# Fused cross-attention and mixture-of-experts block: who copies pair 1 and who normalises pair 2 behind the first scores

## The edit

GpSimd normalises the rows of pair 2 (sequences 4 and 5) right after it has computed their rstd, and VectorE no longer does. ScalarE copies both banks of pair 1's q and k, four copies more than before, and VectorE none of them. VectorE's order behind the statistics of pair 2 becomes: four maxima of sequence 0, four maxima of sequence 1. The semaphores of the copies are counted by bank now (q_copied_0, q_copied_1, k_copied_0, k_copied_1) and no longer by engine; each wait keeps its bank and its count. The renamed waits are left out below.

```diff
@@ GpSimd
             normaliser(0, 4, 6, "mv1_ready", 6)
+            pool.wait_ge(S_("rstd1_ready"), 3)
+            pool.wait_ge(S_("x_T"), 1)
+            for t in (4, 5):
+                pool.tensor_scalar(xhat[:, t % 4, :], x_sb[:, t, :], mv[:, 0, t, 0:1], rstd[:, 0, t:t + 1],
+                                   ALU.subtract, ALU.mult).then_inc(S_("xhat_ready"), 1)
             pool.memset(v_sb[:, :, :, HD:VW], 1.0).then_inc(S_("v_ones"), 1)
             pool.dma_start(dn_w[:, :, :], down.rearrange("e i h -> i e h")).then_inc(ld["dn"], 16)
@@ ScalarE
-            def k_copy(p):
-                act.wait_ge(S_("k_proj_0"), p + 1)
+            def k_copy(p, t=0):
+                act.wait_ge(S_(f"k_proj_{t}"), p + 1)
                 for u in range(2):
-                    spread(k_f[:, 2 * u, pair(p)], K_BANK(p, 0)[:, 0:PN], u, first[:, 1 - u:2 - u], "k_by_act")
+                    spread(k_f[:, 2 * u + t, pair(p)], K_BANK(p, t)[:, 0:PN], u, first[:, 1 - u:2 - u], f"k_copied_{t}")
...
             context_copy(1)
-            q_copy(1)
+            q_copy(1, 0)
+            q_copy(1, 1)
             mT_copy(0)
-            k_copy(1)
+            k_copy(1, 0)
+            k_copy(1, 1)
             input_copy(2)
@@ VectorE
             pair_stats(2)
-            normalise_pair(2)
             for c in range(NC):
                 max_chunk(0, c)
-            q_copy(1)
-            k_copy(1)
             for c in range(NC):
                 max_chunk(1, c)
```

More of the change, by code:

```diff
@@ L345, in spread, with q_copy @@
                 act.activation(out_, in_, ACT.Identity, bias=bias, scale=mine[:, u:u + 1]).then_inc(S_(done), 1)
-            def k_copy(p):
-                act.wait_ge(S_("k_proj_0"), p + 1)
+            def k_copy(p, t=0):
+                act.wait_ge(S_(f"k_proj_{t}"), p + 1)
                 for u in range(2):
-                    spread(k_f[:, 2 * u, pair(p)], K_BANK(p, 0)[:, 0:PN], u, first[:, 1 - u:2 - u], "k_by_act")
-            def q_copy(p):
-                act.wait_ge(S_("q_proj_0"), p + 1)
+                    spread(k_f[:, 2 * u + t, pair(p)], K_BANK(p, t)[:, 0:PN], u, first[:, 1 - u:2 - u], f"k_copied_{t}")
+            def q_copy(p, t=0):
+                act.wait_ge(S_(f"q_proj_{t}"), p + 1)
                 for u in range(2):
-                    spread(q_f[:, 2 * u, pair(p)], Q_BANK(p, 0)[:, 0:PN], u, zero_col[:, :], "q_by_act")
+                    spread(q_f[:, 2 * u + t, pair(p)], Q_BANK(p, t)[:, 0:PN], u, zero_col[:, :], f"q_copied_{t}")
             def values(g):
@@ L569, in k_copy @@
                 for u in range(2):
-                    spread(k_f[:, 2 * u + 1, pair(p)], K_BANK(p, 1)[:, 0:PN], u, first[:, 1 - u:2 - u], "k_by_dve")
+                    spread(k_f[:, 2 * u + 1, pair(p)], K_BANK(p, 1)[:, 0:PN], u, first[:, 1 - u:2 - u], "k_copied_1")
             def q_copy(p):
@@ L574, in q_copy @@
                 for u in range(2):
-                    spread(q_f[:, 2 * u + 1, pair(p)], Q_BANK(p, 1)[:, 0:PN], u, zero_col[:, :], "q_by_dve")
+                    spread(q_f[:, 2 * u + 1, pair(p)], Q_BANK(p, 1)[:, 0:PN], u, zero_col[:, :], "q_copied_1")
             def merge(n):
@@ L817, in context_T @@
                 if p in (1, 2):
-                    pe.wait_ge(S_("k_by_dve"), 2 * p)
+                    pe.wait_ge(S_("k_copied_1"), 2 * p)
                 if p == 3:
@@ L827, in x_T @@
                 if p in (1, 2):
-                    pe.wait_ge(S_("k_by_act"), 2 * p)
+                    pe.wait_ge(S_("k_copied_0"), 2 * p)
                 if p == 3:
@@ L858, in q_proj @@
                 if p == 1:
-                    pe.wait_ge(S_("q_by_act"), 2)
-                    pe.wait_ge(S_("q_by_dve"), 2)
+                    pe.wait_ge(S_("q_copied_0"), 2)
+                    pe.wait_ge(S_("q_copied_1"), 2)
                 if p == 2:
@@ L875, in v_proj @@
                 if g == 0:
-                    pe.wait_ge(S_("q_by_act"), 4)
-                    pe.wait_ge(S_("q_by_dve"), 4)
+                    pe.wait_ge(S_("q_copied_0"), 4)
+                    pe.wait_ge(S_("q_copied_1"), 4)
                     pe.wait_ge(S_("mT_copied"), 1)
@@ L893, in scores @@
                     if s_js[0] == 0 and s % 2 == 0:
-                        for by in ("q_by_act", "q_by_dve", "k_by_act", "k_by_dve"):
+                        for by in ("q_copied_0", "q_copied_1", "k_copied_0", "k_copied_1"):
                             pe.wait_ge(S_(by), 2 * (s // 2 + 1))
@@ L934, in max_T @@
                 if b == 4:
-                    pe.wait_ge(S_("q_by_dve"), 8)
+                    pe.wait_ge(S_("q_copied_1"), 8)
                 if b == 5:
-                    pe.wait_ge(S_("k_by_dve"), 8)
+                    pe.wait_ge(S_("k_copied_1"), 8)
                 if b == 6:
@@ L1019, in values @@
                 if b == 2:
-                    pe.wait_ge(S_("q_by_act"), 8)
+                    pe.wait_ge(S_("q_copied_0"), 8)
                 if b == 3:
-                    pe.wait_ge(S_("k_by_act"), 8)
+                    pe.wait_ge(S_("k_copied_0"), 8)
                 if b > GT:
@@ L1142, in _ @@
                     pe.wait_ge(ld["wo"], 16)
-                    pe.wait_ge(S_("k_by_dve"), 6)
+                    pe.wait_ge(S_("k_copied_1"), 6)
                     for ic in range(HC):
@@ L1168, in _ @@
                     pe.wait_ge(ld["dnA"], 64)
-                    pe.wait_ge(S_("k_by_act"), 6)
-                    pe.wait_ge(S_("q_by_act"), 6)
-                    pe.wait_ge(S_("q_by_dve"), 6)
+                    pe.wait_ge(S_("k_copied_0"), 6)
+                    pe.wait_ge(S_("q_copied_0"), 6)
+                    pe.wait_ge(S_("q_copied_1"), 6)
                     lora_products(range(3))
```

## The computation

```python
# attention
xn = layernorm(x)
q = xn @ Wq.T
k, v = split(ctx @ Wkv.T)
scores = q . k / 4, causal
x = x + (softmax(scores) @ v) @ Wout.T
# experts: 8, the top 2 of the router are used, each weight with a LoRA term
xn = layernorm(x)
gates, h = split(xn @ (gate_up + 2 * A @ B))
out_e = (silu(gates) * h) @ (down + 2 * A @ B)
x = x + sum over the chosen experts of weight_e * out_e
```

## Baseline

| | before |
|---|---|
| median of three runs | 166.98 us (166.35 to 167.42) |
| profiled execution, its own time | 165.62 us |
| profiled execution, span of the core | 163.9 us |
| TensorE busy | 151.0 us, 92% of the span |
| VectorE busy | 105.4 us, 64% |
| ScalarE busy | 80.1 us, 49% |
| GpSimd busy | 53.7 us, 33% |
| TensorE's wait for the first maxima (DVE m_sb L594) | 1.7 us, once |
| TensorE's granted clock | 0.9 or more in all 40 slices |

### Its profile

How to read it: one execution, slowest core, us unless ns; L and a number is a source line. 1 busy time by engine, 2 the same in 40 slices (tenths; PEclk the granted TensorE clock), 3 DMA queues, 4 the chain that set the end, 5 groups by cost and what they waited for, 6 DMA issues and landing times.

```text
span 163.9 us, 3777 instructions
## 1 busy us (share of the span) xinstructions
PE 151.0 (92%) x1481; PEld 119.7 (73%) x1481; DVE 105.4 (64%) x224; ACT 80.1 (49%) x161; POOL 53.7 (33%) x93
## 2 busy tenths in 40 slices
PE   0598599999999999999999999999999999999991
PEld 0275366676786677777887887888888888888991
DVE  2757887695957664884459835884696348744443
ACT  1364247654675757766676452664463222222230
POOL 5271401245638575777773124351000000000000
PEclk9999999999999999999999999999999999999999
DMA  5999960000000000000000017600000873000003
GB/s 130 308 263 200 258 213 0 2 7 5 4 4 1 3 6 4 2 4 2 4 0 0 4 42 244 231 4 0 2 0 15 224 278 130 0 0 0 4 0 128
DMA packets 13041, 11.18 MB, mean 68 GB/s; under 512 B 6456, under 2 KB 10448, under 8 KB 13024
## 3 DMA queue, kind: packets, MB, share of 16 engines
q1 hardware_dynamic: 9584, 7.14, 16.4%
q0 software_dynamic: 544, 2.10, 4.5%
q10 hardware_dynamic: 2896, 1.70, 4.1%
HBM read 9.79 MB, written 1.08 MB: 66 GB/s over the span
## 4 chain that ended last, share of the span: by engine, by line
PE 77%; DVE 13%; issue 2%; DMA 2%; ACT 2%; POOL 1%; DVEq 0%; ACTq 0%
PE bank L804 37%; PE bank L1093 11%; PE bank L914 7%; DVE m_sb L594 4%; PE bank L1030 4%; PE bank L900 4%; PE bank L921 3%; DMA x_sb<-in_x 2%; PE bank L979 2%; DVE xhat L553 2%; PE bank L1011 1%; PE bank L833 1%; PE bank L885 1%; PE bank L990 1%; DVE up_w L587 1%
## 5 line engine op out<-in xcount | busy, mean ns | idle before, releaser
L295 POOL TENSOR_SCALAR_AFFINE_SELECT probsT<-probsT 128x512 f32<-128x512 f32 x32 | 19.8, 638 | 21.3 <-ACT probsT L391 21.3
L391 ACT ACTIVATE probsT<-bank 128x512 f32<-128x512 f32 x32 | 18.0, 590 | 17.3 <-PE bank L921 17.3
L804 PE MATMUL bank<-xT_hi,up_hi 128*128 128x512 f32 x64 | 26.1, 407 | 0.0
L594 DVE TENSOR_REDUCE m_sb<-bank 128x4 f32<-128x512 f32 x32 | 20.4, 683 | 8.7 <-PE bank L914 8.7
L804 PE MATMUL bank<-xT_hi,up_lo 128*128 128x512 f32 x64 | 25.3, 395 | 0.0
L804 PE MATMUL bank<-xT_lo,up_hi 128*128 128x512 f32 x64 | 25.3, 395 | 0.0
L318 ACT ACTIVATE h_hi<-h_f 128x512 fp32r<-128x512 f32 x16 | 10.1, 631 | 29.9 <-PE bank L1093 24.9
L677 DVE TENSOR_TENSOR h_lo<-h_f,h_hi 128x512 fp32r<-128x512 f32 x16 | 12.5, 780 | 10.1 <-ACT h_hi L318 10.1
L921 PE MATMUL bank<-q_f,k_f 32*128 32x128 f32 x256 | 18.6, 283 | 0.0
L1093 PE MATMUL bank<-dn_hi,h_hi 128*128 128x256 f32 x64 | 18.2, 285 | 0.1
L1093 PE MATMUL bank<-dn_hi,h_lo 128*128 128x256 f32 x64 | 17.9, 279 | 0.0
(11 more groups left out here) (137 smaller groups left out, 284.8 us busy)
## 6 DMA issues: line engine op xcount, KB each, us to landing
probsT<-weights SPq DMA_DIRECT2D x16, 256.0 KB, 5.3
x_sb<-in_x SPq DMA_DIRECT2D x4, 256.0 KB, 4.4
up_w<-in_L_ffn_gate_up_proj ACTq DMA_DIRECT2D x1, 1024.0 KB, 10.3
up_w<-in_L_ffn_gate_up_proj POOLq DMA_DIRECT2D x1, 1024.0 KB, 7.4
dn_w<-in_L_ffn_down_proj POOLq DMA_DIRECT2D x1, 1024.0 KB, 7.1
out<-x_sb SPq DMA_DIRECT2D x4, 256.0 KB, 2.2
ctx_sb<-in_ctx ACTq DMA_DIRECT2D x2, 128.0 KB, 5.6
wq_raw<-in_L_xattn_Wq ACTq DMA_DIRECT2D x1, 256.0 KB, 5.5
```

The lines of the kernel that those rows point to most:

```text
L295: pool.affine_select(out=ch, in_=ch, compare_op=ALU.is_ge, fill=0.0, base=0, pattern=[[0, 4], [1, P]], channel_multiplier=-1).then_inc(S_( ...
L391: act.activation(probsT[:, b % 2, 4 * j:4 * j + 4, :].rearrange("p h n -> p (h n)"), bank[2 + j % 2][:, :], ACT.Exp).then_inc(S_("exp_done ...
L594: dve.reduce_max(m_sb[:, b % 2, :].rearrange("p (u j t) -> p j u t", u=2, t=2)[:, c], S_BANK(b, c)[:, :].rearrange("p (u t n) -> p u t n", ...
L804: last = pe.matmul(out_, a, m, start=start and i == 0, stop=stop and i == len(pairs) - 1, **kw)
```

## A guess before measuring

The prediction took TensorE to be 92% busy over the span, but idle 1.7 us behind the first scores, waiting for VectorE's maxima. Sum: 166.98 - 1.7 + 0.1 + 0.1 = 165.5 us, range 164.9 to 166.6.

## On the chip

Change in run time: -0.92%.

| | before | after |
|---|---|---|
| median | 166.49 us (165.59 to 167.51, 13 runs) | 165.19 us (164.00 to 166.08, 13 runs) |
| ratio after / before | | 0.9908, 95% interval 0.9883 to 0.9932 |
| profiled execution, span | 163.9 us | 164.4 us |
| TensorE busy | 151.0 us | 151.3 us |
| VectorE busy | 105.4 us | 102.4 us |

The change makes the kernel faster by 0.92% (0.68 to 1.17%). The medians differ by 1.3 us; the ratio of 0.9908 is 1.5 us of 166.49, and its interval 1.1 to 2.0 us.

The account below looks back on a forecast made before the run.

Parts of the forecast that it names:

- The gain of 1.7 us at the transpose of the maxima: TensorE's transpose of the first maxima: released by the k projection at 18.7 us, it no longer idles, 1.7 us off.
- That most of it reaches the end: Dense TensorE chain behind the context transposes: most of the 1.7 us gain should reach the kernel's end.
- 0.1 us for the context transposes: TensorE's context transposes after the input transposes: they meet ScalarE's last k copy with nothing to spare, 0.1 us added.
- 0.1 us for the reload of the maxima through full DMA queues: Reload before the transposed scores: issued 1.4 us earlier into queues full of weights, may land late, 0.1 us added.
- GpSimd's normalisation: Pair 2 on GpSimd: two normalisations, even at 1277 ns each, end by 19.5 us, before their transposes at about 20.9.
- The strongest way to a slower kernel: GpSimd's normalisation over 2.3 us a sequence delays input transposes, down weights and reload of the maxima: about 167.6 us.
- ScalarE's extra copies: Pair 1's q and k: ScalarE pays four more copies at 0.51 us each, k ending at 21.5 us.

## Afterwards

### Why the prediction was right

The main cause of the outcome is one instruction order: the first four maxima on VectorE had stood behind the normalisation of pair 2, which itself waited for GpSimd; TensorE stood idle for 1.7 us until they came. Moving that normalisation behind the maxima, still on VectorE and with nothing else changed, took the wait away and gave a ratio of 0.9866 (0.9840 to 0.9893). The whole change gave 0.9903 (0.9871 to 0.9934) beside it on the same chip, and 0.9908 (0.9883 to 0.9932) in the first measurement.

- **The gain of 1.7 us at the transpose of the maxima.** The prediction read it from TensorE's wait between the end of the k projection and the maxima. The stretch from the start of the first scores to the start of the copy of the second maxima shrank from 12.71 to 11.00 us, 1.71 us. The forecast was worked out as the smaller of two times: the maxima's new end and the end of the k projection. In the changed kernel the four maxima took 2.48 us from 17.53 us on, ending at about 20.0, and the k projection at 20.07, so both were nearly equal and the k projection was the last by less than a tenth.
- **That most of it reaches the end.** The chain of the changed kernel stays 0.32 to 0.35 us ahead of that of before from 28 to 102 us although it started the first scores 1.39 us behind, so the whole 1.71 us is kept up to there. From the first scores to the last output stores, before took 145.64 us and two further profiles of the changed kernel 144.02 us each: 1.62 us reach the end.
- **0.1 us for the context transposes.** The prediction added it because they would just meet ScalarE's last k copy. This was zero: those copies ended at 22.47 us, while TensorE was still busy with the input transposes, from 22.25 to 22.9. The copies went at 0.47 to 0.48 us each, four in 1.89 us, and not at the 0.51 us assumed.
- **0.1 us for the reload of the maxima through full DMA queues.** The prediction has it going out 1.4 us earlier. It went out 4.36 us behind the start of the first scores against 6.05 before, so 1.69 us earlier. The cost was zero in five of six profiles with early maxima and 0.13 us in one, where one of the two loads landed 4.25 us behind its issue. As a mean the term was too large; as a risk it was real, since in four of the other five TensorE's usual gap of 0.42 us ahead of the transposed scores ended with this landing.
- **GpSimd's normalisation.** The prediction bounded it by GpSimd's subtraction of a weight slice, 1277 ns an instruction. It took 1219 ns: almost the bound, though it has half the elements of the subtraction it was bounded by. The prediction called it half the size but did not count on half the time, and it ended 1.5 us before it was needed. The strongest way to a slower kernel, over 2.3 us a sequence, was far off.
- **What the prediction took for part of the bargain.** It priced ScalarE's extra copies as a payment and never asked what they bought. They bought nothing that can be measured: with them alone the kernel ran at 1.0007 (0.9975 to 1.0040) of before, and VectorE spent the time they freed in waiting for the second scores, 2.32 us in place of 0.51.
- **The absolute time.** 165.5 us was forecast, 165.19 measured. The forecast started from three runs with a median of 166.98 us; over 13 runs before is 166.49. Against that the gain is 1.3 us by medians and 1.5 by the ratio of 0.9908, the forecast gain was 1.5, and the traced one is 1.71 in the stretch and 1.62 to the last stores, 0.97% of before and inside the measured 0.68 to 1.17%. That 1.5 was both forecast and measured is partly luck: the two terms of 0.1 us that brought 1.7 down to 1.5 were zero in the profiled change, and the 0.1 us that was lost arose between 102 and 117 us, where no term of the prediction stood. What it is made of stays open.

The profiled span alone would have misled: it was 0.5 us longer after the change. Upstream of the change 1.39 us were lost, 1.08 of them in the eight matmuls of pair 0's q projection, and 0.71 us behind it in one late return of the router's weights; the change touches neither, and its own 1.71 us stand against them. The same changed kernel had spans of 163.2 and 162.5 us in two more profiles.

### What to carry to other kernels

When an engine makes two results and the matmul engine waits for only one of them, put that one first before giving any work to another engine: here the moved line was worth all of it, the other engines' help nothing that could be measured. Ask of each piece of work taken off an engine what the engine waits for next; if it is the matmul engine, the freed time becomes idle time. And compare single traces by the length of the changed stretch between two fixed instructions, since here it repeated to 0.01 us in seven of eight profiles while the spans scattered by more than a microsecond.

### What the runs showed of the hardware

**GpSimd against VectorE on the same operation.** Normalising one 128x256 float32 tile, one input with two per-partition scalars, took GpSimd 1209 to 1229 ns and VectorE a median of 405 ns. The two lines, from the view of the tile in the changed kernel (duration in ns, min/median/max, first and last start):

```profile
L560 DVE TENSOR_SCALAR xhat<-x_sb,mv,rstd x6: 395/405/632, 6.7 to 42.1; 128x256 f32<-128x256 f32 x6
L275 POOL TENSOR_SCALAR xhat<-x_sb,mv,rstd x2: 1209/1219/1229, 18.3 to 19.5; 128x256 f32<-128x256 f32 x2
```

That is a factor of 3.0. The Trainium skill, GPSIMD Engine Reference, section 4.1 (Engine selection), has GpSimd about twice as slow for elementwise operations with two inputs and roughly at line rate for one. This trace does not agree for an operation with one tensor and two scalars; the measurement decides.

**The first matmuls of a launch.** The four matmuls of pair 0's k projection took 1.15 or 1.16 us in the chain of each of the eight profiles, the same four for pair 1 took 0.63 us, and the eight of pair 0's q projection anything from 1.94 to 3.17 us, against 1.92 for pair 1. The granted clock in the rows of these stretches is 1.00, the level of 2.4 GHz, so the rows do not show a lower one; only the durations do. The table of the view by windows for the changed kernel (window, its length, busy us and instructions of each engine, clock, DMA share, GB/s):

```profile
7.40:10.80 3.40, 3.35 (x13) 1.98 (x13) 1.39 (x5) 1.19 (x2) 1.56 (x4) 1.00 1.24 272
10.80:14.00 3.20, 3.20 (x12) 2.60 (x11) 1.86 (x4) 2.04 (x4) 1.57 (x2) 1.00 1.34 186
17.40:19.40 2.00, 2.00 (x15) 1.47 (x10) 1.87 (x4) 0.79 (x2) 1.83 (x2) 1.00 0.93 234
```

The last row is pair 1's q projection. It ran at full speed beside DMA traffic of 234 GB/s, more than the 186 GB/s beside pair 0's slow one, so the traffic does not explain the difference.

The Trainium skill, TensorE: Matmul & The Clock Gate, Part 1, says that an idle TensorE runs at 1.2 GHz, that activity lifts it to 2.4, and that the moment differs from run to run. The durations of the first matmuls, up to 1.8 times the later ones, and the scatter of 1.2 us in the q projection agree with that, while the recorded clock does not show it; no run here was made to test it.

**A small round trip that only sometimes fits.** From the transpose of the router's weights to the first expert's weighing, through memory and back, took 6.33 to 6.48 us in the six profiles without a wait on TensorE behind it, 6.80 us in that of ScalarE's copies alone, where TensorE stood 0.32 us, and 7.19 us in the first of the change, where it stood 0.71 us.
